# Other places for values, turned rows, queries and keys in an attention stage, and picks turned ahead of a gather

### Which function is being tuned?

```python
# x: 8 batches x 512 rows x 512 columns; context: 8 x 77 x 384
x = x + tanh(g_xattn[0]) * L0_xattn(layernorm(x), ctx)   # changed here: order of the work
x = x + tanh(g_ffn[0])   * L0_ffn(layernorm(x))          # changed here: its gather
x = x + tanh(g_xattn[1]) * L1_xattn(x, ctx)              # untouched
x = x + tanh(g_ffn[1])   * L1_ffn(x)                     # untouched, the longest part

def L0_xattn(x, context):          # 8 heads of 64
    q, k, v = x @ Wq, context @ Wk, context @ Wv
    attn = softmax(q k^T / 8)      # per head, 512 x 77
    return (attn v) @ Wout + bout

def L0_ffn(x):                     # groups of 32 rows, 32 experts x 4 sets = 128 choices
    logits = grouped @ Wc + bc + tie
    perm = (logits == max over the 32 rows of a group)
    permuted = perm^T @ grouped    # the gather: each choice picks one row of each group
    inner = relu(permuted @ W1 + b1)
    return perm @ (inner @ W2 + b2)
```

### What was edited?

Order of pieces in the attention stage, picks in the gather stage.

At the start of the stage ScalarE no longer waits for the load of wq ahead of the context copies, but after the second keys copy. The last four keys alternate with the four first turned rows, and the values of batch 0 come ahead of its queries. In a batch the values of the next batch come first, then its turned rows (two ahead of `attended`, two behind it), and its queries in the second and third quarter; VectorE subtracts the low rows later, and on ScalarE the copy of out of the third tile stands ahead of the choice rows. In the gather stage the picks of all eight batches are turned at once, each into a bank of its own, ahead of the bias, in place of one batch at a time between the gathers.

```diff
--- before.py
+++ after.py
@@ -178,11 +178,13 @@
             for turn in turns:
                 number[turn] = len(number)
 
-        numbered(*(("C", i) for i in range(CTX_TILES)), *(("K", i) for i in range(2 * DC)))
-        numbered(*(("X", 0, c) for c in range(DC)), *(("Q", 0, m) for m in range(DC)), ("V", 0))
+        numbered(*(("C", i) for i in range(CTX_TILES)), *(("K", i) for i in range(DC)))
+        for c in range(DC):
+            numbered(("K", DC + c), ("X", 0, c))
+        numbered(("V", 0), *(("Q", 0, m) for m in range(DC)))
         for b in range(B):
             if b + 1 < B:
-                numbered(*(("X", b + 1, c) for c in range(DC)), *(("Q", b + 1, m) for m in range(DC)), ("V", b + 1))
+                numbered(("V", b + 1), *(("X", b + 1, c) for c in range(DC)), *(("Q", b + 1, m) for m in range(DC)))
             if b:
                 numbered(*(("G", b - 1, c) for c in range(DC)), ("L", b - 1))
         numbered(*(("G", B - 1, c) for c in range(DC)), ("L", B - 1))
@@ -289,57 +291,64 @@
                 act.wait_ge(s_out, n + 1)
                 copy(out_h[:], p_out[:], s_oute)
 
-            act.wait_ge(s_w["wq"], 16)
             for i in range(CTX_TILES):
                 full("C", i)
                 w = min(P, B * M - P * i)
                 copy(ctx_t[:, :, P * i:P * i + w], bank("C", i)[:, 0:CC * P].rearrange("p (c m) -> p c m", c=CC)[:, :, 0:w], s_ev)
-            copy(wq_h[:], wq[:], s_wh)
-            for i in range(2 * DC):
+
+            def keys(i):
                 full("K", i)
                 half = B // 2 * M
                 copy(k_t[:, i // 2, i % 2 * half:(i % 2 + 1) * half], bank("K", i)[:, 0:half], s_ev)
+
+            keys(0)
+            keys(1)
+            act.wait_ge(s_w["wq"], 16)
+            copy(wq_h[:], wq[:], s_wh)
+            keys(2)
+            keys(3)
             for c in range(DC):
+                keys(DC + c)
                 rows_high(0, c)
+            values(0)
             act.wait_ge(s_w["wout"], 16)
             copy(wout_h[:], wout[:], s_wh)
             act.wait_ge(s_wl, 1)
             for m in range(DC):
                 query(0, m)
-            values(0)
             exps(0)
             for b in range(B):
                 behind, n = b + 1 < B, TPB * b
 
                 if behind:
+                    values(b + 1)
+                exps(n + 1)
+                picks_copied(n)
+                if behind:
                     rows_high(b + 1, 0)
                     rows_high(b + 1, 1)
-                picks_copied(n)
+                out_copied(n)
                 if behind:
                     rows_high(b + 1, 2)
                     rows_high(b + 1, 3)
-                exps(n + 1)
-                out_copied(n)
-                if behind:
-                    query(b + 1, 0)
 
                 picks_copied(n + 1)
                 exps(n + 2)
                 if behind:
+                    query(b + 1, 0)
+                out_copied(n + 1)
+                if behind:
                     query(b + 1, 1)
-                out_copied(n + 1)
-                if behind:
-                    query(b + 1, 2)
 
                 picks_copied(n + 2)
                 exps(n + 3)
                 if behind:
-                    query(b + 1, 3)
+                    query(b + 1, 2)
+                out_copied(n + 2)
                 if b:
                     choice_rows(b - 1)
-                out_copied(n + 2)
-                if behind:
-                    values(b + 1)
+                if behind:
+                    query(b + 1, 3)
 
                 if b:
                     choice_turned(b - 1, 0)
@@ -454,17 +463,17 @@
 
                 if b >= 2:
                     logits(b - 2)
-                if behind:
-                    low_rows(b + 1, 0)
-                    low_rows(b + 1, 1)
                 center(n + 1)
                 if b:
                     residual(n - 1)
+                normalise(n + 1)
+                if behind:
+                    low_rows(b + 1, 0)
+                    low_rows(b + 1, 1)
+                low_out(n)
                 if behind:
                     low_rows(b + 1, 2)
                     low_rows(b + 1, 3)
-                normalise(n + 1)
-                low_out(n)
                 if b:
                     choice_stats(b - 1)
 
@@ -615,15 +624,16 @@
                 contexts(i)
             pe.wait_ge(s_w["wk"], 16)
             pe.wait_ge(s_ev, CTX_TILES)
-            for i in range(2 * DC):
+            for i in range(DC):
                 keys(i)
             for c in range(DC):
+                keys(DC + c)
                 rows(0, c)
+            pe.wait_ge(s_w["wv"], 16)
+            values(0)
             pe.wait_ge(s_wl, 1)
             for m in range(DC):
                 query(0, m)
-            pe.wait_ge(s_w["wv"], 16)
-            values(0)
             sim(0)
             pe.wait_ge(s_w["wc"], 32)
             for b in range(B):
@@ -631,15 +641,15 @@
 
                 sim(n + 1)
                 if behind:
+                    values(b + 1)
+                probabilities(n)
+                if behind:
                     rows(b + 1, 0)
                     rows(b + 1, 1)
-                probabilities(n)
+                attended(n)
                 if behind:
                     rows(b + 1, 2)
                     rows(b + 1, 3)
-                attended(n)
-                if behind:
-                    query(b + 1, 0)
                 if b == 0:
                     pe.wait_ge(s_wl, 2)
                 projected(n)
@@ -647,26 +657,26 @@
                 sim(n + 2)
                 probabilities(n + 1)
                 if behind:
+                    query(b + 1, 0)
+                attended(n + 1)
+                if behind:
                     query(b + 1, 1)
-                attended(n + 1)
-                if behind:
-                    query(b + 1, 2)
                 projected(n + 1)
 
                 sim(n + 3)
                 probabilities(n + 2)
                 if behind:
+                    query(b + 1, 2)
+                attended(n + 2)
+                if behind:
                     query(b + 1, 3)
-                attended(n + 2)
-                if behind:
-                    values(b + 1)
                 projected(n + 2)
 
-                if behind:
-                    sim(n + 4)
                 if b:
                     choice_rows(b - 1, 0)
                     choice_rows(b - 1, 1)
+                if behind:
+                    sim(n + 4)
                 probabilities(n + 3)
                 if b:
                     choice_rows(b - 1, 2)
@@ -743,20 +753,17 @@
 
         @block.scalar
         def _(act):
-            act.wait_ge(s_b1t, 1)
-            nc.scalar.activation(b1[:], p_a[:, 0, 0:QUADS], ACT.Copy).then_inc(s_b1, 1)
-            def picks(b):
+            for b in range(B):
                 act.wait_ge(s_pt, b + 1)
-                nc.scalar.activation(k.pick[:, TPB * b:TPB * (b + 1), :], p_a[:, BANKS * (b % 2), :].rearrange("p (t e) -> p t e", t=TPB),
+                nc.scalar.activation(k.pick[:, TPB * b:TPB * (b + 1), :], p_a[:, b, :].rearrange("p (t e) -> p t e", t=TPB),
                                      ACT.Copy).then_inc(s_pick, 1)
-
-            picks(0)
+                if b == 1:
+                    act.wait_ge(s_b1t, 1)
+                    nc.scalar.activation(b1[:], p_a[:, 0, 0:QUADS], ACT.Copy).then_inc(s_b1, 1)
             for c in range(DC):
                 if c:
                     act.wait_ge(s_w1, SETS * c)
                 for b in range(B):
-                    if c == 0 and b + 1 < B:
-                        picks(b + 1)
                     for q in (0, 1):
                         to, src = gathered(act, c, b, q)
                         nc.scalar.activation(to, src, ACT.Copy).then_inc(s_ge[q], 1)
@@ -805,27 +812,20 @@
         @block.tensor
         def _(pe):
             mm = nc.tensor.matmul
+            for b in range(B):
+                for t in range(TPB):
+                    tile = TPB * b + t
+                    last = nc.tensor.transpose(p_a[:, b, t * ES:(t + 1) * ES], k.pick_t[:, tile * P:(tile + 1) * P], k.ident[:])
+                last.then_inc(s_pt, 1)
             pe.wait_ge(s_b, 16 * SETS)
+            pe.wait_ge(s_pick, 1)
             nc.tensor.transpose(p_a[:, 0, 0:QUADS], b1_n[:], k.ident[0:QUADS, 0:QUADS]).then_inc(s_b1t, 1)
             pe.wait_ge(s_b1, 1)
-
-            def picks(b):
-                if b >= 2:
-                    for q in range(BANKS):
-                        pe.wait_ge(s_ge[q], b - 1)
-                for t in range(TPB):
-                    tile = TPB * b + t
-                    last = nc.tensor.transpose(p_a[:, BANKS * (b % 2), t * ES:(t + 1) * ES], k.pick_t[:, tile * P:(tile + 1) * P], k.ident[:])
-                last.then_inc(s_pt, 1)
-
-            picks(0)
             for c in range(DC):
                 for b in range(B):
```

(18 more changed lines are left out.)

### What did one profiled run look like?

The page is one execution under the profiler, slowest core; times in us unless marked ns, Lnnn a source line. Parts: engine busy times, 40 slices in busy tenths (PEclk is TensorE's granted clock), DMA queues, the critical chain, the costliest instruction groups (busy, mean ns, idle before and its releaser), DMA issues.

```text
span 3103.8 us, 43566 instructions
## 1 busy us (share of the span) xinstructions
PE 2769.2 (89%) x17091; PEld 2248.1 (72%) x17091; DVE 1620.5 (52%) x3008; ACT 880.7 (28%) x1658; POOL 673.3 (22%) x832
## 2 busy tenths in 40 slices
PE   6999976678799865999999999999999999999990
PEld 4676754555556544898798898898888898898880
DVE  3565646654537457635545535545545445446346
ACT  2333332355522221312212212212222222222115
POOL 2111100000023113123233233233233232222112
PEclk9999987899889887999999999999999999999995
DMA  5000002531201162312313323223213223223146
GB/s 178 1 1 1 1 1 46 83 56 29 65 3 60 42 237 62 95 24 60 97 28 72 85 35 74 76 44 76 68 43 85 58 49 85 51 45 99 18 126 226
DMA packets 289957, 200.83 MB, mean 65 GB/s; under 512 B 156437, under 2 KB 223845, under 8 KB 289765
## 3 DMA queue, kind: packets, MB, share of 16 engines
q1 hardware_dynamic: 267493, 155.26, 17.5%
q0 software_dynamic: 21568, 41.97, 7.5%
q10 hardware_dynamic: 704, 0.95, 0.1%
HBM read 143.04 MB, written 55.05 MB: 64 GB/s over the span
## 4 chain that ended last, share of the span: by engine, by line
PE 48%; DVE 6%; ACT 3%; issue 2%; DMA 1%; SPq 0%; POOL 0%; ACTq 0%; DVEq 0%; POOLq 0%
PE e_p_h L2063 8%; PE e_p_y L2080 8%; PE e_p_h L2065 8%; PE e_p_y L2082 8%; PE e_p_h L2064 8%; PE e_p_y L2081 8%; DVE e_w_tr L1906 1%; DVE e_w_l L1912 1%; DVE e_w_l L1913 1%; ACT e_hid L1856 1%; ACT e_w_h L1834 1%; DVE e_hid_h L1935 1%; DMA e_w_raw<-in_L_ffn_fc_w 1%; ACT e_p_y L1879 1%; ACT e_p_y L1886 1%
## 5 line engine op out<-in xcount | busy, mean ns | idle before, releaser
L2063 PE MATMUL e_p_h<-e_rows_h,e_w_h 128*128 128x384 f32 (+1 forms) x1536 | 546.4, 356 | 6.8 <-DVE e_rows_l L2031 4.0
L2065 PE MATMUL e_p_h<-e_rows_h,e_w_l 128*128 128x384 f32 (+1 forms) x1536 | 547.0, 356 | 0.0
L2064 PE MATMUL e_p_h<-e_rows_l,e_w_h 128*128 128x384 f32 (+1 forms) x1536 | 544.2, 354 | 0.0
L1935 DVE CAST e_hid_h<-e_hid 128x384 fp32r<-128x384 f32 (+1 forms) x384 | 149.9, 390 | 751.4 <-PE e_p_y L2082 548.0
L2080 PE MATMUL e_p_y<-e_w_h,e_hid_h 128*128 128x512 f32 x1280 | 506.6, 396 | 0.0
L2081 PE MATMUL e_p_y<-e_w_l,e_hid_h 128*128 128x512 f32 x1280 | 505.1, 395 | 0.0
L2082 PE MATMUL e_p_y<-e_w_h,e_hid_l 128*128 128x512 f32 x1280 | 505.1, 395 | 0.0
L1771 POOL DMA_INDIRECT e_got<-normed_rows,e_index x304 | 313.1, 1030 | 82.2 <-issue 77.8
L2063 PEld LDWEIGHTS e_p_h<-e_rows_h,e_w_h 128*128 128x128 f32 x1536 | 289.1, 188 | 43.5 <-DVE e_w_l L1913 6.5
L1856 ACT ACTIVATE e_hid<-e_p_h,e_b_rest 128x384 f32<-128x384 f32 x256 | 147.4, 576 | 590.3 <-PE e_p_h L2065 489.6
L2064 PEld LDWEIGHTS e_p_h<-e_rows_l,e_w_h 128*128 128x128 f32 x1536 | 289.0, 188 | 31.3
(11 more groups left out here) (309 smaller groups left out, 3776.3 us busy)
## 6 DMA issues: line engine op xcount, KB each, us to landing
e_w_raw<-in_L_ffn_fc_w SPq DMA_DIRECT2D x512, 64.0 KB, 2.1
e_w_raw<-in_L_ffn_fc_w SPq DMA_DIRECT2D x128, 256.0 KB, 2.8
x_resident<-in_x SPq DMA_DIRECT2D x8, 1024.0 KB, 13.0
f_w<-in_L_ffn_W SPq DMA_DIRECT2D x32, 256.0 KB, 3.9
s_w<-in_L_ffn_W SPq DMA_DIRECT2D x128, 64.0 KB, 2.2
x_rows<-x_resident SPq DMA_DIRECT2D x8, 1024.0 KB, 4.3
normed_rows<-r_xn SPq DMA_DIRECT2D x8, 1024.0 KB, 4.5
sum_rows<-r_xn SPq DMA_DIRECT2D x8, 1024.0 KB, 6.6
```

Source lines behind the costliest of these rows:

```text
L1935: nc.vector.tensor_copy(hid_h[:, bank, 0:w], hid[:, 0:w]).then_inc(s_hh, 1)
L2063: mm(o, hi, rows_h[:, b, cols], start=b == 0, stop=False)
L2064: mm(o, hi, rows_l[:, b, cols], start=False, stop=False)
L2065: last = mm(o, lo, rows_h[:, b, cols], start=False, stop=b == DC - 1)
```

### How fast was the old version?

| | |
|---|---|
| time, median of 3 runs | 3105.18 us (3102.59 to 3112.48) |
| the profiled execution: its time, its span | 3105.49 us, 3103.8 us |
| busy of the span: TensorE (PE), VectorE (DVE), ScalarE (ACT), GpSimd (POOL) | 2769.2 us (89%), 1620.5 us (52%), 880.7 us (28%), 673.3 us (22%) |
| TensorE busy in 25 us, at 0 to 25, 25 to 50, 225 to 250, 250 to 275 us | 4.55, 22.54, 24.05, 22.83 us |
| TensorE busy in 25 us, at 475 to 500, 500 to 525 us | 13.28, 16.87 us |

### What was predicted before the run?

The prediction added up TensorE's waits in the first 525 of 3105 us: start -7.5, batches -12 and perhaps -2, gather -6.5, sum -28 us. That gave 3077 us, shaded to 3079 us, range 3068 to 3093.

### What happened to the run time?

The kernel now needs 1.1% less time.

The changed kernel takes 3072.9 us (median of 4 runs, 3067.9 to 3079.49) beside 3108.83 us for the kernel before (median of 4, 3102.59 to 3115.18): a ratio of 0.9887, 95% interval 0.9863 to 0.9911, so about 35 us (28 to 43) are gone. The profiled execution has a span of 3074.1 us, against 3103.8 us.

The account below looks back on a forecast made before the run.

Parts of the forecast that it names:

- Start: Start of the kernel: earlier keys and filled idle time, less a wait of the first similarity, net -7.5 us.
- its parts (-6, -2 and +0.8): Start: keys about 6 us earlier, about 2 us idle around low rows filled, first similarity waiting about 0.8 us.
- Batches: Attention batches: most TensorE waits ahead of projection and first query go, -12 us over seven batches, perhaps -2 us from clock.
- 1.3 us were to stay: First quarter of a batch: only two turned rows between attended and projected, so about 1.3 us a batch kept.
- the clock, put at -2 us: Attention batches: perhaps -2 us from fewer clock drops.
- Gather: Gather of chunk 0: with picks turned ahead, gather and copy overlap, about 2.4 us a batch; net -6.5 us.
- the late start: Gather stage: gathers start some 4 us later, behind all turns and the bias; VectorE's copies wait for the bias too.
- the later stages: Everything after the first 525 us: said to keep its instructions; 3077 us shaded to 3079 for what a moved wait returns.
- The forecast way to be slower: Projections wait some 3 us longer in seven batches, late turns eat the gather's gain: about 3116 us, chance 0.02.

### Why was the prediction right, and where its terms were off?

The prediction gave 3079 us with a range of 3068 to 3093, and 3072.9 us were measured; the way and the size held, but two of three terms were too small, and a loss was not foreseen that made up for much of it. The main cause of the gain is that TensorE waits less in the first sixth of the span: 38.7 us are gone up to the first product of the gather stage, 7.5 us at the start, 19.8 us in the batches of the attention stage and 11.4 us in the gather. A part of this, 6.1 us in the middle batches, is TensorE's clock, which no longer falls there.

**Start, forecast -7.5 us, measured -7.5 us.** The forecast said that ScalarE's first context copy stood behind the load of wq, and that keys would start some 6 us earlier. They start at 17.62 in place of 24.27 us. The 2.27 us of waits around the first turned and low rows went as forecast, and the first similarity waits 0.69 us for the last query copy, where 0.8 us were forecast. With the wait for wq moved alone the first similarity came 5.1 us earlier; the rest is the order of copies and pieces, since with the wait alone TensorE still waited 2.14 us at the third keys, behind ScalarE's wait for wq and its copy. That the term is right to a tenth is luck: its parts (-6, -2 and +0.8) add to -7.2 us, and the kernels with the old start reached the first similarity anywhere from 58.1 to 59.8 us, the changed kernel in a second profile at 49.81 us.

**Batches, forecast -12 us for waits and -2 us for the clock, measured -19.8 us.** The waits came out at the size forecast: 3.1 us a batch, of which 1.3 us were to stay; 1.3 us stay (7.6 us in six batches), and a batch without a clock fall went from 48.91 to 46.80 us. Both figures hold by some luck. The rows behind the 3.1 us count two waits of 2.02 us in the last batch; a middle batch waited 0.95 us ahead of the third projection, 1.74 us ahead of the first query and 0.4 us in small waits. And the 1.3 us were to stay ahead of the first projection of a batch; they stay ahead of `attended` (0.45 and 0.24 us) and of the turned rows (0.59 us).

The step that failed in this term is the clock, put at -2 us without a count of the falls. Before, TensorE's granted clock fell to half in four of six middle batches, behind a wait of 1.74 us ahead of the first query, and each fall cost 1.5 us (a batch of 50.44 for 48.91 us): 6.1 us in these batches, all of which went. The strongest single edit in this stage is the smallest: the copy of out, 0.6 us, was queued on ScalarE behind four choice rows of 2.92 us together, and the projection waited 0.95 us for it. Put ahead of them alone, the stage went from 416.6 to 398.6 us, and the kernel from 3106.49 to 3095.45 us; in its profile 1.7 us of those 18.0 us were lost again at the start and 7.1 us in later stages, all with unchanged instructions. The other places of values, turned rows and queries alone gave 408.9 us for the stage and 3100.04 us for the kernel. The two overlap: with either of them the clock stayed up through the six middle batches, and with the copy put ahead it did so although the 1.74 us wait was still there. Each was profiled once, but three kernels with the old batches show falls in four, three and three of six, and four profiles with either edit or both show none. Why one wait less is enough is not shown.

The Trainium skill, "TensorE: Matmul & The Clock Gate", section "A second HAM failure mode: psum-queue depth-cycling", tells of a kernel in which frequent short idle times between groups of matmuls make the clock go down and up again and again. The trace agrees in so far as waits of 0.95 and 1.74 us a batch came with four falls in six batches, and with either wait gone there was none.

**Gather, forecast -6.5 us, measured -11.4 us.** The mechanism was right: turns of picks between the gathers made each gather wait for the copies of the one just before, and without them the eight gathers take 18.5 in place of 31.1 us. The step that failed is the late start: all turns ahead of the first gather were priced at 4 us of delay, with more for VectorE's copies behind the bias. The first gather came only 1.2 us later in its stage (7.99 for 6.83 us): 32 turns took 6.46 us, and the load of the bias, for which TensorE had sat idle for the first 4.3 us of the stage before, was covered by them. With the new gather alone the kernel took 3091.16 us, a ratio of 0.9957 (0.9934 to 0.998). Some 2 us of the 11.4 us are the clock and not the order: the granted clock of the stretch was 0.68 before and 0.76 after, and the old and the new gather, compared in two kernels that both had 0.80 there, differ by 9.2 us (34.33 and 25.09 us).

**What the forecast left out: the later stages.** It took them as unchanged, and their instructions are. In the profile they took 9.5 us longer (2501.2 for 2491.7 us), and 2500.7 us in a second profile of the changed kernel. Most of it lies in the second half of the first FFN, whose first 41 us ran at a granted clock of 0.51 in both profiles of the changed kernel and of 0.82 in that of the kernel before. The stretch was 236.3 us long before and 244.1 us after. Kernels with one part of the change each took 2491.7 to 2497.0 us for the same work, at 0.64 to 0.77 in those 41 us, so over the seven profiles the lower clock goes with the longer time. What tips the clock there was not isolated and stays open, and so does whether every execution of the changed kernel has this loss. The forecast's small terms (-28 us in sum, shaded to 3079 us) and this loss worked against each other, so that the total came out close is in part luck.

The forecast way to be slower, longer waits ahead of the projection in each batch and turns that eat the gather's gain, did not come: no wait ahead of the projection is left in the middle batches, and the eight gathers got 12.6 us shorter.

### What carries over to other kernels?

On an engine that works its list in order, put the short copy that another engine waits for ahead of long work that nobody needs yet, and a wait for a load no earlier than its first use. When a wait on the path is priced, look at the granted clock behind it as well: in six batches the two waits took 16.1 us and the clock falls that came with them 6.1 us more, and with one of the two waits removed no fall was left in those batches. Before two versions of a stage are compared, compare their clock: the old gather took from 34.3 to 41.3 us in four kernels that all ran the same instructions there. A double buffer is only one if nothing between its uses needs the same buffer; the turns of picks had made two sets of banks work as one.

### What was not expected of the hardware?

A wait of 1.74 us stood in front of the first query in each of six middle batches, in the kernel before and in one that differs from it only by the swap of ScalarE's copy of out and the choice rows. In the first the clock fell behind it in four of them; in the other, which had lost a wait of 0.95 us that stood some 22 us ahead of it, it fell in none.

An untouched stage got slower: with the same instructions its first 41 us ran at a granted clock of 0.51 for 0.82, with TensorE busy 32.8 of 41 us, twice in two profiles. Whether the earlier arrival is the cause is not shown. What is shown is that in these profiles the time saved early did not all reach the end, and that a sum over the changed stages alone (-38.7 us) overstated the measured gain (35 us by one comparison, 30 us by the other).
